# Cross attention: audio values projected per head, weighted sums on two column halves, five score banks

### Which function is being tuned?

```python
q = _heads(x @ Wq)
...
def stream(W_k, W_v, ctx):
    kh = _heads(ctx @ W_k)
    vh = _heads(ctx @ W_v)
    a = softmax(einsum('bihd,bjhd->bhij', q, kh) * SCALE, axis=-1)
    return einsum('bhij,bjhd->bihd', a, vh)
out = out + stream(Wk_ip, Wv_ip, ctx_i) * (tanh(alpha) + 1.0)
out = out + stream(Wk_ap, Wv_ap, ctx_a) * (tanh(beta) + 1.0)
return out.reshape(b, nq, INNER) @ Wo + bo
```

### What does the change do?

Instead of multiplying the raw context with the probabilities and the folded matrix afterwards, the kernel projects the audio context to values per head group (fill `v`, four heads at a time, three products of split numbers), and `attend` works on a pair of heads: the values of the even head are the weights of array columns 0 to 63, those of the odd head of columns 64 to 127, each with its own `pT`. `give`, `uT`, `fv`, `acc` and the fills `o` go; the row sums' reciprocals are widened and transposed (fill `rb`), and VectorE multiplies the pair's sum by them. Fill `cp` (text and image) is written in the same transposed layout. The score ring has five banks, and scores run four chunks ahead. The audio gain is folded into the value weights ahead of the loop.

```diff
-RING = 4
+RING = 5
+AHEAD = 4
 HALVES = ((0, AT // 2), (AT // 2, AT))
+VG = 4
+VW = VG * CD
+VF = AT // 2
...
+    fills = list(SMALL.get((n, i), []))
+    if i == 0 and n % 2 == 0 and n // 2 + 1 < CH and ("q", n // 2 + 1) not in fills:
+        fills.append(("q", n // 2 + 1))
+    if n % 8 in (2, 3):
+        fills.append(("v", (n // 8, CHUNKS * (n % 8 - 2) + i)))
+    if n >= 4 and n % 4 == 1 and i == 1:
+        fills.append(("rb", (n - 4) // 4))
+    return fills
...
+def slot_of(h):
+
+    return 1 if h % 2 else h // 2 % 2 * 2
...
-                        for j in range(8):
-                            h = 8 * (arg % 2) + j
-                            mm = nc.tensor.matmul(bank[:, j * CD:(j + 1) * CD], pcT[0:CAT, j // 4, j % 4, :],
-                                                  vcat[0:CAT, h * CD:(h + 1) * CD], start=True, stop=True)
-                    if what == "o":
+                        for j in range(2):
+                            for odd in range(2):
+                                h = 2 * (2 * arg + j) + odd
+                                mm = nc.tensor.matmul(bank[CD * odd:CD * odd + CD, j * S:(j + 1) * S],
+                                                      vcat[0:CAT, h * CD:(h + 1) * CD], pcT[0:CAT, j, odd, :],
+                                                      start=True, stop=True)
+                    if what == "v":
+
+                        g, f = arg
+                        cols = slice(VW * g, VW * g + VW)
+                        for j in range(2):
+                            kt = 2 * f + j
+                            m = min(P, AUD - kt * P)
+                            keys = slice(kt * P, kt * P + m)
+                            for i, (k_part, w_part) in enumerate(((cTh, wvh), (cTh, wvl), (cTl, wvh))):
+                                mm = nc.tensor.matmul(bank[0:m, j * VW:(j + 1) * VW], k_part[:, keys], w_part[:, cols],
+                                                      start=(i == 0), stop=(i == 2))
+                    if what == "rb":
+
+                        pe.wait_ge(rsum_ready, b * HP + arg + 1)
+                        for t in range(TT):
+                            mm = nc.tensor.transpose(bank[:, t * P:(t + 1) * P], rwide[:, t, :, :].rearrange("p h d -> p (h d)"),
+                                                     ident[:, :])
...
-                def attend(h, half):
+                def attend(p, half):
 
                     if half == 0:
-                        wait_past(pe, u_sb, b * CH + h)
-                        wait_fill(*[FILL_AT[("t", (TT * h + t, i))] for t in range(TT) for i in range(CHUNKS)])
+                        wait_past(pe, o_sb, b * HP + p)
+                        wait_fill(*[FILL_AT[("t", (4 * p + n, i))] for n in range(4) for i in range(CHUNKS)],
+                                  *[FILL_AT[("v", (p // 2, f))] for f in range(VF)])
                     for kt in range(*HALVES[half]):
                         m = min(P, AUD - kt * P)
-                        mm = nc.tensor.matmul(ps_u[:, 0:S], cx[0:m, kt, :], pT[0:m, h % 2, kt, :],
-                                              start=(kt == 0), stop=(kt == AT - 1), skip_group_check=True)
+                        for odd in range(2):
+                            at = VW // 2 * (p % 2) + CD * odd
+                            mm = nc.tensor.matmul(ps_o[CD * odd:CD * odd + CD, 0:S], va[0:m, kt, at:at + CD],
+                                                  pT[0:m, slot_of(2 * p + odd), kt, :],
+                                                  start=(kt == 0), stop=(kt == AT - 1), skip_group_check=True)
                     if half == 1:
-                        mm.then_inc(u_ps, 1)
-
-                def give(h):
-
-                    pe.wait_ge(u_sb, b * CH + h + 1)
-                    wait_past(pe, y_read, b * CH + h)
-                    for t in range(TT):
-                        mm = nc.tensor.matmul(ps_y[:, t * D:(t + 1) * D], uT[:, t * P:(t + 1) * P], fv[:, h, :],
-                                              start=True, stop=True)
-                    mm.then_inc(y_ps, 1)
+                        mm.then_inc(o_ps, 1)
 
...
-                    score(0, i)
-                pe.wait_ge(copied, 3 * (b + 1))
+                for k in range(AHEAD):
+                    score(k // CHUNKS, k % CHUNKS)
+                for what, arg in HEAD:
+                    use(what, arg)
+                pe.wait_ge(copied, b + 1)
                 for n in range(UNITS):
                     for i in range(CHUNKS):
                         turn(n, i)
-                        if n + 1 < UNITS:
-                            score(n + 1, i)
+                        k = n * CHUNKS + i + AHEAD
+                        if k < UNITS * CHUNKS:
+                            score(k // CHUNKS, k % CHUNKS)
                         for what, arg in after_scores(n, i):
                             use(what, arg)
-                    if n % 2 == 0 and n >= 4:
-                        give(n // 2 - 2)
-                    if n >= 2:
-                        attend(n // 2 - 1, n % 2)
+                    if n >= 4 and n % 4 < 2:
+                        attend(n // 4 - 1, n % 4)
                 if more:
                     transpose_inputs(b + 1)
...
+                eng.wait_ge(o_sb, b * HP + min(2 * arg + 2, HP - 1))
+                for j in range(2):
+                    p, src = 2 * arg + j, bank[:, j * S:(j + 1) * S]
+                    if p < HP - 1:
+                        ins = nc.vector.tensor_tensor(oT[:, p, :], src, oT[:, p, :], ALU.add)
+                    else:
+                        ins = nc.vector.tensor_copy(oT[:, p, :], src)
+                ins.then_inc(fill_sb[name], 1)
+                return
+            if what == "rb":
+                wait_past(eng, o_sb, b * HP + arg)
+                dst, src = rb[:, :], bank[:, 0:S]
+            if what == "v":
+                g, f = arg
+                wait_past(eng, o_ps, b * HP + 2 * g)
+                dst, src = va[:, 2 * f:2 * f + 2, :], bank[:, :].rearrange("p (a n) -> p a n", a=2)
+                if f == VF - 1:
+                    m = AUD - (AT - 1) * P
+                    copy(va[:, AT - 2, :], src[:, 0, :])
+                    dst, src = va[0:m, AT - 1, :], bank[0:m, VW:]
...
-                def add_head(h):
-
-                    dve.wait_ge(exps, b * UNITS * CHUNKS + (h + 1) * TT * CHUNKS)
-                    own.link(nc.vector.tensor_reduce(rsum[:, h, :], sums[:, TT * h:TT * h + TT, :], AX, ALU.add))
-                    own.link(nc.vector.reciprocal(rsum[:, h, :], rsum[:, h, :]))
-                    dve.wait_ge(y_ps, b * CH + h + 1)
-                    for t in range(TT):
-                        y, rt = ps_y[:, t * D:(t + 1) * D], rsum[:, h, t:t + 1]
-                        if h == 0:
-                            ins = nc.vector.tensor_scalar(acc[:, t, :], y, rt, None, ALU.mult)
-                        else:
-                            ins = nc.vector.scalar_tensor_tensor(acc[:, t, :], y, rt, acc[:, t, :], ALU.mult, ALU.add)
-                        if t == 0:
-                            own.count(ins)
-                    ins.then_inc(y_read, 1)
-                    dve.wait_ge(y_read, b * CH + h + 1)
-                    own.settle()
+                def reciprocals(p):
+
+                    dve.wait_ge(exps, b * UNITS * CHUNKS + (p + 1) * 4 * CHUNKS)
+                    both = rsum[:, 2 * p:2 * p + 2, :].rearrange("p h t -> p (h t)")
+                    own.link(nc.vector.tensor_reduce(both, sums[:, 4 * p:4 * p + 4, :], AX, ALU.add))
+                    own.link(nc.vector.reciprocal(both, both))
+                    nc.vector.tensor_copy(rwide[:, :, :, :], bc(rsum[:, 2 * p:2 * p + 2, :].rearrange("p h t -> p t h"), 3, CD))\
+                        .then_inc(rsum_ready, 1)
+
+                def normalise_pair(p):
+
+                    dve.wait_ge(o_ps, b * HP + p + 1)
+                    e, n = emptied(FILL_AT[("rb", p)])
+                    dve.wait_ge(fill_sb[e], b * PER_TURN[e] + (BEFORE[e] + n))
+                    if p < HP - 1:
+                        nc.vector.tensor_tensor(oT[:, p, :], ps_o[:, 0:S], rb[:, :], ALU.mult).then_inc(o_sb, 1)
+                    else:
+                        own.link(nc.vector.tensor_tensor(rb[:, :], ps_o[:, 0:S], rb[:, :], ALU.mult))
+                        nc.vector.tensor_tensor(oT[:, p, :], oT[:, p, :], rb[:, :], ALU.add).then_inc(o_sb, 1)
 
```

More of the change, by code:

```diff
@@ L1708, in by_act @@
         return arg[0] == 1
-    if what == "c":
-        return arg % 2 == 0
-    return what in ("tq", "kt", "vc", "cp", "o")
-def after_scores(n, i):
-    if i == CHUNKS - 1 and n % 2 == 0:
-        return [("q", n // 2 + 1)] if n // 2 + 1 < CH else []
-    return [SMALL[n, i]] if (n, i) in SMALL else []
+    if what == "v":
+        return arg[1] % 2 == 0
+    if what == "tq":
+        return arg >= 2
+    return what in ("kt", "vc", "rb", "c")
+def after_scores(n, i):
```

(136 more changed lines are left out.)

58 lines of the change are left out of this document (24 added, 34 removed), and 12 rows, old and new, of the table SMALL.

### Where does the old version spend its time?

The page is one execution under the profiler, slowest core; times in us unless marked ns, Lnnn a source line. Parts: engine busy times, 40 slices in busy tenths (PEclk is TensorE's granted clock), DMA queues, the critical chain, the costliest instruction groups (busy, mean ns, idle before and its releaser), DMA issues. The chain is left out here.

```text
span 7804.0 us, 104376 instructions
## 1 busy us (share of the span) xinstructions
PE 5942.7 (76%) x33834; PEld 4963.4 (64%) x33834; DVE 5059.6 (65%) x8716; ACT 2721.1 (35%) x7154; POOL 906.1 (12%) x500
## 2 busy tenths in 40 slices
PE   4444469986800016999999999999999999998698
PEld 3333358874700015887788778877887788787476
DVE  8999954443598974676667666766676667665312
ACT  3323234441100002444444444444444444443234
POOL 3333310000000750000000000000000000001000
PEclk6555579997955558999999999999999999998799
DMA  0000000003000001000000000000000000000000
GB/s 9 7 6 7 6 15 9 10 13 92 0 0 0 2 13 64 14 18 19 23 12 18 19 23 12 18 19 23 12 18 19 23 12 18 21 16 17 8 11 14
DMA packets 255483, 127.51 MB, mean 16 GB/s; under 512 B 143657, under 2 KB 248001, under 8 KB 252737
## 3 DMA queue, kind: packets, MB, share of 16 engines
q1 hardware_dynamic: 255041, 121.95, 5.7%
HBM read 71.19 MB, written 50.72 MB: 16 GB/s over the span
## 5 line engine op out<-in xcount | busy, mean ns | idle before, releaser
L2094 PE MATMUL cross_ps_u<-cross_pT,cross_cx 128*128 128x256 f32 (+1 forms) x6144 | 1416.3, 380 | 0.5 <-ACT cross_uT L2215 0.5
L2314 DVE COPY cross_pT<-cross_fill 128x512 f32<-128x512 f32 x1024 | 703.8, 687 | 847.4 <-PE cross_fill L2023 801.7
L2094 PEld LDWEIGHTS cross_ps_u<-cross_pT,cross_cx 128*128 128x128 f32 (+1 forms) x6144 | 1139.4, 190 | 146.9 <-ACT cross_uT L2215 0.9
L2337 DVE TENSOR_REDUCE cross_max<-cross_ring 128x1 f32<-128x512 f32 (+1 forms) x1536 | 1035.2, 678 | 257.1 <-PE cross_ring L2009 248.9
L2244 ACT ACTIVATE cross_prob<-cross_ring,cross_negmax 128x512 f32<-128x512 f32 (+1 forms) x1536 | 1024.5, 676 | 468.9 <-DVE cross_negmax L2340 465.7
L2023 PE MATMUL cross_fill<-const_ident,cross_prob 128*128 128x128 f32 (+1 forms) x6144 | 944.9, 276 | 133.7 <-ACT cross_prob L2244 83.2
L2023 PEld LDWEIGHTS cross_fill<-const_ident,cross_prob 128*128 128x128 f32 (+1 forms) x6144 | 734.7, 141 | 369.6 <-issue 122.7
L2009 PE MATMUL cross_ring<-cross_cTh,cross_qh 128*128 128x512 f32 (+1 forms) x1536 | 735.4, 479 | 36.1 <-DVEq L2159 19.6
L1630 PE MATMUL dout_ps<-dout_w,delta_o 128*128 x512 | 61.3, 282 | 791.9 <-DMA dout_w<-in_delta_out_dram 782.2
L2215 ACT ACTIVATE cross_pT<-cross_fill 128x384 f32<-128x384 f32 (+1 forms) x1024 | 336.0, 381 | 905.4 <-PE cross_fill L2023 904.1
L2009 PE MATMUL cross_ring<-cross_cTh,cross_ql 128*128 128x512 f32 (+1 forms) x1536 | 605.3, 394 | 0.0
(11 more groups left out here) (399 smaller groups left out, 10768.6 us busy)
## 6 DMA issues: line engine op xcount, KB each, us to landing
skew_rel_dram<-cross_ext SPq DMA_DIRECT2D x16, 1632.0 KB, 5.3
cross_cs<-in_ctx_dram SPq DMA_DIRECT2D x16, 704.0 KB
cross_rel<-skew_rel_dram SPq DMA_DIRECT2D x16, 616.0 KB, 4.7
skew_prob_dram<-cross_pcat SPq DMA_DIRECT2D x16, 616.0 KB, 5.5
ffn_w<-in_ffn_w_dram SPq DMA_DIRECT2D x32, 256.0 KB, 2.7
experts_w<-in_moe_w_dram SPq DMA_DIRECT2D x16, 256.0 KB, 2.9
dproj_wpad<-in_delta_w_dram SPq DMA_DIRECT2D x1, 3000.0 KB, 10.6
cross_pcat<-skew_prob_dram SPq DMA_DIRECT2D x16, 152.0 KB, 3.5
```

What stands on the lines that cost most here:

```text
L2094: mm = nc.tensor.matmul(ps_u[:, 0:S], cx[0:m, kt, :], pT[0:m, h % 2, kt, :], start=(kt == 0), stop=(kt == AT - 1), skip_group_check=True)
L2314: return nc.vector.tensor_copy(dst, src)
L2337: own.count(nc.vector.tensor_reduce(max3[:, n % 2, i:i + 1], ring[k % RING][:, 0:CHUNK[i]], AX, ALU.max))
```

### What were the times without the change?

| | before |
|---|---|
| median of three runs (lowest, highest) | 7813.37 us (7810.0, 7816.14) |
| span of the profiled execution | 7804.0 us |
| PE busy over the span | 5942.7 us (76%) |
| VectorE (DVE) busy | 5059.6 us (65%) |
| ScalarE (ACT) busy | 2721.1 us (35%) |
| mean granted TensorE clock, whole span | 0.864 |

### What was expected?

The prediction took TensorE to bound the kernel: minus 708, 156 and 64 us, plus 495 for the value projection, net minus 430, with about 105 us given back, gives 7490 us, range 7370 to 7720.

### What happened to the run time?

Run time went up by 2.4%.

The changed kernel takes 7996.51 us (median of 4 runs, 7991.33 to 7998.91) where the kernel before takes 7814.76 us: a ratio of 1.0235, 95% interval 1.022 to 1.0249. It is slower.

The account below looks back on a forecast made before the run.

Parts of the forecast that it names:

- TensorE bounds the stage, so the sum is one of its time: Where the change acts, TensorE is busy 257 of 268 us a batch, so its time over 16 batches was summed.
- a net saving of 430: TensorE's time over 16 batches: minus 708, 156 and 64 us, plus 495 us for the value projection.
- The two column halves run side by side: In the weighted sums, products of both halves were assumed to run in parallel, halving 1416 us: minus 708 us.
- The way to the other side: Weighted sums and text/image products: halves don't overlap, 708 and 64 us stay, about 8150 us; slower by over 0.2%: chance 0.22.
- The value projection adds 495 us: New projection of context to values: 144 products of 256 columns a batch, 2304 at 215 ns, adding 495 us.
- About 105 us are given back, because units are uneven: Work between scores and transposes becomes uneven; about 105 us lost, with weight loads possibly limiting the pairs too.
- units without weighted sums or projections: Such units leave the chain maximum, exponential, transpose too little cover; part of the about 105 us given back.

### Why was the prediction wrong?

The prediction was 7490 us (7370 to 7720), faster; the kernel became 2.35% slower, 7996.51 us. Point by point:

- *TensorE bounds the stage, so the sum is one of its time.* True of the kernel before, where TensorE was busy 257 of 268 us in a batch; false of the changed one. Over the program TensorE was busy 286.9 us less, where a net saving of 430 was forecast, and idle 478.5 us more, which makes the 191.6 us by which the profiled span grew. Part of the saving did not show, since products that stayed took longer, at a mean granted clock of 0.853 instead of 0.864: all score products together 1489.0 us instead of 1439.6, the transposes 1012.1 instead of 944.9. The forecast had no term for that. The order in which work is interleaved had hidden VectorE's and ScalarE's part, and the change altered that order.
- *The two column halves run side by side.* Right: the sums fell from 1416.3 to 733.8 us, 682.5 us where 708 were forecast. The way to the other side that the prediction named, halves that don't overlap, was not what happened. The Trainium skill, TensorEngine Tiling (Array Packing), section Key Properties, says that different tiles can load weights and multiply in parallel; the trace agrees, 24 records of half width in 2.81 us where 12 of full width took 2.75.
- *The value projection adds 495 us.* Too much: its 2304 products kept TensorE busy 344.8 us. The price came from three rows of score products that overlap one another in the pipeline, so their busy times must not be added (1945 us as a sum, 1439.6 us as the time in which any of them ran). In the lines below, of TensorE alone, starts lie about 0.12 us apart (six products in 0.71 us, from 5086.24 to 5086.95); at that pace 2304 would take some 272 us. The forecast erred against the change there, so this is not why it became slower.
- *About 105 us are given back, because units are uneven.* This is the step that failed: where 105 us were put for lost cover, TensorE's idle time grew by 478.5 us, and after the longest stalls its granted clock was at 0.50. The prediction had named one mechanism, units without weighted sums or projections, and sized it by feel. The early q fill, which the change brings with its deeper lookahead, stood in no term.

```profile
5086.24 0.28 PE L2119 MATMUL cross_fill<-cross_wvh,cross_cTh 128*128 128x256 f32 x1
5086.36 0.28 PE L2119 MATMUL cross_fill<-cross_wvl,cross_cTh 128*128 128x256 f32 x1
5086.48 0.28 PE L2119 MATMUL cross_fill<-cross_wvh,cross_cTl 128*128 128x256 f32 x1
...
5086.95 0.60 PE L2058 MATMUL cross_fill<-const_ident,cross_prob 128*128 128x128 f32 x4
```

The main cause of the slower time is the place of the q fill, the product that makes the next head's scaled queries: at an equal lookahead it is worth 343.9 us. The fourth chunk of score lookahead needs them sooner, so the change moves the fill from behind the third chunk of a unit, where 2.75 us of weighted sum followed, to behind the first. There it holds one of only two fill banks until VectorE has split it in three steps, and the next transposes wait for that bank. Where VectorE is late with a long text step, or its cast waits for GpSimd, the wait grows to 3.1 us. With the fill put back and a lookahead of three the kernel took 7806.05 us, no different from the 7807.9 us of the kernel before; with a lookahead of three and the fill left early it took 8149.95 us, and the difference of the two is the 343.9 us. The lookahead itself helps (153.4 us with the fill early), which is less than the early fill costs. A stall costs more than its wait here: of the 195.5 us that putting both back took off the profiled span, 105.1 were TensorE's busy time, shorter for the same products.

Why the change is then not faster, though 682.5 us of sums are gone, is in large part the bunching. A weighted sum behind a unit's last transposes covers the time in which ScalarE copies them and makes the next exponential. Before, every unit but the first two of a batch ended with 2.75 us of such work, and TensorE waited for exponentials only at the start of units 0 to 2, which follow no sum (the three such waits of one batch):

```profile
4327.07 0.66 PE L2023 MATMUL cross_fill<-const_ident,cross_prob 128*128 128x128 f32 x4 [1.76 <-ACT cross_prob L2244]
...
4334.89 0.66 PE L2023 MATMUL cross_fill<-const_ident,cross_prob 128*128 128x128 f32 x4 [1.32 <-ACT cross_prob L2244]
...
4343.26 1.12 PE L2023 MATMUL cross_fill<-const_ident,cross_prob 128*128 128x128 f32 x4 [2.09 <-ACT cross_prob L2244]
```

After, two of four units end with a sum; of the others, half have 0.71 us of projection behind their last transposes and half nothing. Behind most of these TensorE waits 0.7 to 1.5 us for the next exponential, and with late q fill and a lookahead of three 1.0 to 1.8 us behind each. In this last kernel, both halves of a sum after one of four units took 8026.32 us where halves after two of four took 7806.05: only the order differs, and it costs 220 us. Quarters after every unit took 7633.59 us; this run repeats tiles to fit the memory and has one more slot for transposes and a later normalisation, so the 172 us that it saves show the way but not the order's exact share. And the kernel before with half of its key tiles left out took 7367.77 us in one run: with the old order, 440 of the 708 us of sums taken away showed as time.

Two more changes were tried alone in the changed kernel as it is: moving the text stream's steps gave 158 us, moving one projection copy from ScalarE to VectorE 83 us. Beside the late q fill they gave together only 8 us (7798.51 against 7806.05), within the noise. The long steps and the early fill thus share their loss: in unit 16, where a long step meets the early fill, TensorE idles 5.5 us on average, and 2.3 us with the late fill, and curing either recovers most of the loss. The moved copy collides with the late split. How the 478.5 us divide exactly among the stalls stays open, for they are not additive; the wait of about 3.5 us a batch for the first query copies was not tried, nor were a third fill bank, the fill behind the second chunk, or four score banks instead of five.

### What carries over to other kernels?

Work of the bounding engine that is taken away also goes as cover: before pricing such a saving, look at what stands behind it in each unit of the loop and at how long the next dependence takes, not at the mean busy share. Keep such cover spread evenly, since what exceeds the wait in one unit does not help the next. A deeper lookahead pulls its producers forward too; see which buffer they then hold, and for how long.

### What did the runs show of the hardware?

A cast from SBUF to SBUF on VectorE can wait until a GpSimd instruction ends. In the changed kernel 32 of the 256 casts of the q split took over 0.4 us, and these are just the ones that began while GpSimd was running an instruction. The same cast in the changed kernel, and then with the q fill late (engine, count: shortest, median and longest ns):

```profile
L2198 DVE CAST cross_qh<-cross_upper x256: 293/294/3016, 3023.9 to 7326.3; 128x256 fp32r<-128x256 f32 x128
```

```profile
L2198 DVE CAST cross_qh<-cross_upper x256: 293/293/1066, 3020.2 to 7135.1; 128x256 fp32r<-128x256 f32 x128
```

In unit 16 it ran from 5064.48 to 5067.49 us, ending 0.15 us after GpSimd's 4.34 us subtraction that began at 5063.00, while a maximum read from PSUM at 5063.43 took its usual 0.68 us beside GpSimd. The Trainium skill, SBUF — State Buffer, section SBUF: two separate sides, says that some VectorE instructions and GpSimd share a port pair that is locked for a whole instruction, so that the other one blocks; the trace agrees, with 3.01 us for 0.29.

Products of the two column halves into the same PSUM bank, each with its own stream of 128 rows of 4-byte floats, overlapped almost fully (2.81 us for 24 records, where 12 of full width took 2.75). And TensorE's clock was at 0.50, the 1.2 GHz level, behind stalls of 2.17 and 2.32 us in unit 16, where one weighted sum then took 4.72 us instead of 2.81.
